# A graph network's second layer: edge lists of gathered blocks loaded by SyncE, doubled store buffers, later transposition

### What does this kernel compute?

```python
def ref0(x, W0, b0, W1, b1, W2, b2, edge_src, edge_dst):
    n, depth = x.shape[0], W0.shape[0]                 # depth is 2
    for i in range(depth):
        h_self = x @ W1[i] + b1[i]
        h_nb = x @ W0[i] + b0[i]
        agg = jax.ops.segment_sum(h_nb[edge_src], edge_dst, num_segments=n)
        x = jnp.concatenate([h_self, agg], axis=-1) @ W2[i] + b2[i]
        x = x / jnp.std(x, axis=-1, ddof=1, keepdims=True)
    return x

def ref1(x, edge_index, edge_attr, mW1, mb1, mW2, mb2, gW1, gb1, gW2, gb2, uW1, ub1, uW2, ub2, ln_g, ln_b):
    src, dst = edge_index
    edge_input = jnp.concatenate([x[src], edge_attr], axis=-1)
    messages = gelu(edge_input @ mW1 + mb1) @ mW2 + mb2
    gates = sigmoid(gelu(edge_input @ gW1 + gb1) @ gW2 + gb2)
    aggregated = jax.ops.segment_sum(messages * gates, dst, num_segments=x.shape[0])
    ...

h = jnp.maximum(layernorm(x), 0.0)
x = x + ref0(h, ...)
h = jnp.maximum(layernorm(x), 0.0)
return x + ref1(h, edge_index, edge_attr_32, ...)
```

### What does the change do?

In the second layer only: the two edge lists of a gathered block come by a plain DMA from SyncE, which reads the list's start from `z_idx` into a register; the plain DMA always reads a whole list, so the padded lists are longer (`PADS`). SyncE issues the next block's lists at the head of the second of the three steps, ahead of that step's dense halves, and only after a semaphore tells that the first pair of the current gathered block has been summed. GpSimd then issues gathers alone. The lists have a semaphore per buffer. The buffers `mid` and `pre_row` become two each, and the stores of `y_sum`, `mid` and `pre_row` have a semaphore per buffer, so a step's chain waits for the stores of two steps ago. In a dense step the transposition goes from after matmul 58 to after 66 and the table product from 76 to 82; those of a gathered block go from 64 to 74 and from 82 to 92.

```diff
--- before.py
+++ after.py
@@ -46,7 +46,7 @@
 GR = NG + 1
 HR = ND + 1
 ZROUNDS = (E - 1) // ZE + 1
-PADS = 64
+PADS = ZE
 assert NBODY * 6 + 2 == ND and sum(ZRUN) == ZP
 QUAD = 4
 QPB = WPB // QUAD
@@ -148,7 +148,7 @@
         neg_block = sb("neg_block", [P, NZ])
         z_first = sb("z_first", [P, NZ])
         z_now = sb("z_now", [P, NZ])
-        z_idx = sb("z_idx", [P, NZ], I32)
+        z_idx = sb("z_idx", [P, NZ + 1], I32)
         cb = nc.dram_tensor("cb", (CB_ROWS, 2), F32, kind="Internal").ap()
         e0_dram = nc.dram_tensor("e0_dram", (P, JC), I32, kind="Internal").ap()
         e0_flat = e0_dram.rearrange("p c -> (p c)").rearrange("(o e) -> o e", o=1)
@@ -912,6 +912,16 @@
             pool.indirect_dma_start(to_src, None, src_pad, at).then_inc(rec_in, 16)
             pool.indirect_dma_start(to_dst, None, dst_pad, at).then_inc(rec_in, 16)
 
+        def edge_pads(sp, reg, to_src, to_dst, z, rec_in):
+            sp.reg_load(reg, z_idx[0:1, bass.ds(z, 1)])
+            at = sp.snap(reg, min_val=0, max_val=E)
+            for to, table in ((to_src, src_pad), (to_dst, dst_pad)):
+                sp.dma_start(to, table[bass.ds(at, ZE), :].rearrange("(p t) o -> p (t o)", p=P)).then_inc(rec_in, 16)
+
+        def recs(r, b, h):
+            held = NBODY + 1 - h
+            return r * (32 * held) + (32 * b + 32)
+
         def edge_rows(pool, to, of_src, t, sem):
             return pool.indirect_dma_start(to, None, g_rows, bass.IndirectOffsetOnAxis(of_src[:, t:t + 1], axis=0))\
                 .then_inc(sem, 16)
@@ -1365,8 +1375,8 @@
                     return own.enter_context(nc.sbuf_tensor(tag + name, shape, dt))
 
                 y_in, y_sum = tmp("y_in", [DB, 2, D]), tmp("y_sum", [DB, 2, D])
-                x_row, mid, row = tmp("x_row", [DB, 2, D]), tmp("mid", [DB, D]), tmp("row", [DB, D])
-                pre_row, turned_s = tmp("pre_row", [DB, 2 * D]), tmp("turned_s", [D1, DB])
+                x_row, mid, row = tmp("x_row", [DB, 2, D]), tmp("mid", [DB, 2, D]), tmp("row", [DB, D])
+                pre_row, turned_s = tmp("pre_row", [DB, 2, 2 * D]), tmp("turned_s", [D1, DB])
                 stat, mean_var, std = tmp("stat", [DB, 6]), tmp("mv", [DB, 2]), tmp("std", [DB, 1])
                 stat2, mean_var2 = tmp("stat2", [DB, 6]), tmp("mv2", [DB, 2])
                 std2, shift = tmp("std2", [DB, 1]), tmp("shift", [DB, 1])
...
-                y_ready, x_ready, half_done = ([names(tag + f"{n}{k}")[0] for k in range(2)]
-                                                      for n in ("y_ready", "x_ready", "half_done"))
+                z_rec = [names(tag + f"z_rec{k}")[0] for k in range(2)]
+                y_ready, x_ready, half_done, y_out, mid_out, pre_out = (
+                    [names(tag + f"{n}{k}")[0] for k in range(2)]
+                    for n in ("y_ready", "x_ready", "half_done", "y_out", "mid_out", "pre_out"))
                 a_ready = [[names(tag + f"a_ready{k}{h}")[0] for h in range(2)] for k in range(2)]
                 block = own.enter_context(nc.Block())
 
@@ -1440,10 +1452,24 @@
                 @block.sync
                 def _(sp):
                     regs = [sp.alloc_register(f"{tag}e0_{k}") for k in range(TB)]
+                    z_reg = sp.alloc_register(f"{tag}z_at")
                     sp.sem_inc(part_out, 32)
+
+                    def block_runs(r, z, slot):
+                        sp.wait_ge(z_rel_done, r * NZ + z + 1)
+                        hold(sp)
+                        sp.wait_ge(z_done, r * (NZ * ZP) + (z * ZP + 1))
+                        hold(sp)
+                        edge_pads(sp, z_reg, z_src[:, slot, :], z_dst[:, slot, :], z, z_rec[slot])
 
                     def step(r, i, u, dense, chain, z):
                         d, n = 2 * i + u, r * ND + 2 * i + u
+                        if not chain:
+                            sp.wait_ge(moved, r + 1)
+                            hold(sp)
+                            block_runs(r, 0, 0)
+                        if z and z[2] == 1:
+                            block_runs(r, 2 * z[0] + z[1] + 1, 1 - z[1])
                         if not dense:
                             return
                         for h, (a, b) in enumerate(halves):
@@ -1477,24 +1503,13 @@
                 def _(pool):
                     rounds = rounds_dense(pool)
                     with pool.Fori(0, rounds) as r:
-                        pool.wait_ge(moved, r + 1)
-                        hold(pool)
-
-                        def block_runs(z):
-                            pool.wait_ge(z_rel_done, r * NZ + (z + 1))
-                            hold(pool)
-                            edge_runs(pool, z_src[:, z % 2, :], z_dst[:, z % 2, :], z, z_rec)
-
-                        block_runs(0)
                         for z in range(NZ):
-                            pool.wait_ge(z_rec, r * (32 * NZ) + (32 * z + 32))
+                            pool.wait_ge(z_rec[z % 2], recs(r, z // 2, z % 2))
                             hold(pool)
                             for t in range(ZT):
                                 pool.wait_ge(z_done, r * (ZP * NZ) + (ZP * z + (t + ZP) // 2 + 1))
                                 hold(pool)
                                 edge_rows(pool, z_got[:, t % ZP, :], z_src[:, z % 2, :], t, z_tile[t % ZP])
-                                if t == 20 and z + 1 < NZ:
-                                    block_runs(z + 1)
 
                 @block.vector
                 def _(dve):
@@ -1510,11 +1525,12 @@
                     dve.sem_inc(z_summed, 1)
                     dve.sem_inc(z_mid_done, 1)
                     dve.tensor_copy(z_now[:, :], z_first[:, :]).then_inc(z_now_set, 1)
+                    dve.memset(z_idx[:, NZ:NZ + 1], 0)
                     dve.wait_ge(z_now_set, 1)
-                    dve.tensor_copy(z_idx[:, :], z_now[:, :]).then_inc(moved, 1)
-
-                    def z_relative(at, z, h):
-                        dve.wait_ge(z_rec, at * 32 + 32)
+                    dve.tensor_copy(z_idx[:, 0:NZ], z_now[:, :]).then_inc(moved, 1)
+
+                    def z_relative(r, at, z, b, h):
+                        dve.wait_ge(z_rec[h], recs(r, b, h))
                         hold(dve)
                         dve.tensor_tensor(z_rel[:, :], z_dst[:, h, :],
                                           neg_block[:, bass.ds(z, 1)].broadcast_to([P, ZT]), ALU.add)\
@@ -1570,7 +1586,7 @@
                     def step(r, i, u, dense, chain, z):
                         at = r * NZ + (2 * z[0] + z[1]) if z else None
                         if z and z[2] == 0:
-                            z_relative(at, 2 * z[0] + z[1], z[1])
+                            z_relative(r, at, 2 * z[0] + z[1], z[0], z[1])
                         for j in runs(z) if z else []:
                             z_pair(at, j)
                         if not chain:
@@ -1581,7 +1597,7 @@
                         rows = rows_in(2 * i + u - 1)
                         dve.wait_ge(half_done[1], n + 2)
                         dve.wait_ge(y_ready[v], half * 16 + 16)
-                        dve.wait_ge(y_out, n * 16)
+                        dve.wait_ge(y_out[v], half * 16 + 16)
                         hold(dve)
                         dve.tensor_reduce(y_sum[0:rows, v, :], parts_of(p_y, rows, v), AX.X, ALU.add)\
                             .then_inc(y_used, 1)
@@ -1602,16 +1618,16 @@
                         dve.wait_ge(std_done, n + 1)
                         dve.reciprocal(std[0:rows, :], std[0:rows, :]).then_inc(rstd_done, 1)
                         dve.wait_ge(rstd_done, n)
-                        dve.wait_ge(mid_out, n * 16)
+                        dve.wait_ge(mid_out[v], half * 16 + 16)
                         dve.wait_ge(row_done, n)
                         dve.wait_ge(x_ready[v], half * 16 + 16)
                         hold(dve)
-                        dve.scalar_tensor_tensor(out=mid[0:rows, :], in0=y_sum[0:rows, v, :], scalar=std[0:rows, 0:1],
+                        dve.scalar_tensor_tensor(out=mid[0:rows, v, :], in0=y_sum[0:rows, v, :], scalar=std[0:rows, 0:1],
                                                  in1=x_row[0:rows, v, :], op0=ALU.mult, op1=ALU.add)\
                             .then_inc(mid_done, 1)
                         dve.wait_ge(mid_done, n + 2)
                         hold(dve)
-                        dve.bn_stats(stat2[0:rows, :], mid[0:rows, :]).then_inc(stat2_done, 1)
+                        dve.bn_stats(stat2[0:rows, :], mid[0:rows, v, :]).then_inc(stat2_done, 1)
                         dve.wait_ge(stat2_done, n)
                         dve.wait_ge(std2_done, n)
                         hold(dve)
@@ -1630,13 +1646,14 @@
                         if z and z[2] == 2:
                             z_shift_of(at)
                         if not dense:
-                            dve.wait_ge(z_rec, r * (32 * NZ) + 32 * NZ)
```

(58 more changed lines are left out.)

### What does the profiler show before the change?

How to read it: one execution, slowest core, us unless ns; L and a number is a source line. 1 busy time by engine, 2 the same in 40 slices (tenths; PEclk the granted TensorE clock), 3 DMA queues, 4 the chain that set the end, 5 groups by cost and what they waited for, 6 DMA issues and landing times.

```text
span 7219.5 us, 140400 instructions
## 1 busy us (share of the span) xinstructions
PE 6379.0 (88%) x37124; PEld 5527.4 (77%) x37125; DVE 3798.9 (53%) x14355; ACT 2504.0 (35%) x4837; POOL 4908.8 (68%) x4962
## 2 busy tenths in 40 slices
PE   1099999999988998987999999999999999999998
PEld 1088888888876766666888888888888888888887
DVE  7557787777622222224555555555555555555554
ACT  3056666666511111112233333333233323333333
POOL 1237777777447766656777777777777777777776
PEclk8569999999879999995555555555555555555555
DMA  4256565656578887873333333333333333333332
GB/s 152 87 161 216 212 217 212 216 209 216 181 244 277 284 278 267 272 242 90 94 95 94 94 94 94 94 94 94 94 94 94 94 95 94 94 94 94 94 94 79
DMA packets 497100, 1082.33 MB, mean 150 GB/s; under 512 B 263914, under 2 KB 356211, under 8 KB 457891
## 3 DMA queue, kind: packets, MB, share of 16 engines
q1 hardware_dynamic: 212030, 593.86, 23.3%
q0 software_dynamic: 211632, 454.72, 23.0%
q10 hardware_dynamic: 73074, 29.50, 1.5%
HBM read 778.73 MB, written 302.12 MB: 150 GB/s over the span
## 4 chain that ended last, share of the span: by engine, by line
POOL 41%; issue 13%; POOLq 0%; DMA 0%; PE 0%; DVE 0%; DVEq 0%; ACT 0%; SPq 0%; ACTq 0%
POOL g_got L1908 41%; POOLq L1904 0%; POOLq L180 0%; DMA g_idx<-idx_dram 0%; PE g_seg L2011 0%; DMA g_got<-rows_p,g_idx 0%; DMA g_x_row<-x_mid 0%; DMA out<-g_row 0%; DVEq L1917 0%; ACT L2035 0%; POOLq L1880 0%; DVE g_sums L1920 0%; SPq L429 0%; DVE g_row L2094 0%; PE g_node L1983 0%
## 5 line engine op out<-in xcount | busy, mean ns | idle before, releaser
L1908 POOL DMA_INDIRECT g_got<-rows_p,g_idx x3125 | 2958.0, 947 | 1021.8 <-issue 1021.8
L2001 PE MATMUL g_edge<-w_edge,g_attr 32*128 32x192 f32 (+2 forms) x7500 | 2360.1, 500 | 30.8 <-DMA g_attr<-in_edge_t 30.8
L2001 PEld LDWEIGHTS g_edge<-w_edge,g_attr 32*128 32x128 f32 x7500 | 2044.8, 327 | 98.2 <-issue 74.6
L2011 PEld LDWEIGHTS g_seg<-g_hot,g_msg 128*97 128x97 f32 x6250 | 1067.1, 280 | 571.4 <-DVE g_sums L1920 347.0
L2101 DVE TENSOR_TENSOR g_got<-g_got,g_edge 128x960 f32<-128x960 f32 x625 | 721.5, 1154 | 1440.9 <-DMA g_got<-rows_p,g_idx 1434.7
L2011 PE MATMUL g_seg<-g_hot,g_msg 128*97 128x32 f32 x6250 | 1143.0, 350 | 265.1 <-DVE g_sums L1920 254.6
L2046 ACT ACTIVATE g_got<-g_got 128x480 f32<-128x480 f32 x625 | 376.6, 603 | 2723.0 <-DVE g_got L2101 2723.0
L916 POOL DMA_INDIRECT a_z_got<-g_rows,a_z_src x816 | 969.8, 1189 | 304.7 <-issue 223.2
L882 ACT ACTIVATE blk<-a_build 128x784 bf16<-128x784 f32 x1184 | 966.5, 823 | 469.5 <-PE a_build L877 466.7
L1267 PE MATMUL a_y<-g,blk 128*128 128x288 bf16 x7252 | 1073.9, 287 | 0.2 <-ACT blk L882 0.2
L1715 PE MATMUL b_y<-g,blk 128*128 128x288 bf16 x7252 | 1007.4, 290 | 15.0 <-DMA blk<-blocks_a 15.0
(11 more groups left out here) (273 smaller groups left out, 4671.1 us busy)
## 6 DMA issues: line engine op xcount, KB each, us to landing
blocks_a<-blk SPq DMA_DIRECT2D x148, 1568.0 KB
blk<-blocks_a SPq DMA_DIRECT2D x148, 1568.0 KB
g_got<-rows_p,g_idx POOLq DMA_INDIRECT x3125
g_attr<-in_edge_t SPq DMA_DIRECT2D x625, 80.0 KB
g_rows<-g SPq DMA_DIRECT2D x38, 360.0 KB
a_z_got<-g_rows,a_z_src POOLq DMA_INDIRECT x816
b_z_got<-g_rows,b_z_src POOLq DMA_INDIRECT x816
y_rows<-t_own SPq DMA_DIRECT2D x38, 240.0 KB
```

The source lines that it names most:

```text
L1908: pool.indirect_dma_start(got[:, k, t * pitch:t * pitch + width], None, table, bass.IndirectOffsetOnAxis(idx[:, at:at + 1], axis=0))\
L2001: i = pe.matmul(p_edge[:, RING3[k], a:b], edge[:, k, t * P:(t + 1) * P], w_edge[:, a - first:b - first], start=True, stop=True)
L2011: i = pe.matmul(p_seg[:, 0:WIN], msg[:, k, t, :], hot[:, k, t, :], start=t == 0, stop=t == TPC - 1)
```

### How long did it take before?

| what | us |
|---|---|
| time, median of 3 (7229.26 to 7231.48) | 7229.49 |
| the profiled execution's own time | 7221.46 |
| its span | 7219.5 |
| second layer, first to last dense matmul (L1715) | 2050.6 to 3245.9 |
| TensorE waits in it for gathered rows (L907) | 95.4, 55 times |
| TensorE waits in it for one-hots (L907 for L902) | 15.7, 11 times |
| TensorE waits in it for the row to transpose (L1694) | 14.2, 27 times |
| gated pass, from about 3270 to the end | some 3950 |

### Did it help?

Faster: a run takes 1.6% less time than it did.

The changed kernel takes 7117.39 us (7114.68 to 7120.33) against 7230.07 us: a ratio of 0.9844, 95% interval 0.9827 to 0.9861. It is 113 us faster, where 65 us were forecast, and lies under the forecast range of 7130 to 7205 us. The profiled span went from 7219.5 to 7118.4 us, by 101 us; the profiled execution of the kernel before was itself some 9 us under that kernel's median, so the two traces show a little less than the 113 us. The second layer gave all of it: its dense matmuls ran from 2050.6 to 3245.9 us before (1195.3 us) and start at the same moment now (line L1732 is the L1715 of before).

A forecast was written before the change was run, and what follows sets the result against it. The prediction took TensorE as the floor in the second layer, busy 43.7 us of each 48.4 us block. Its terms, 60 + 20 - 15 = 65 us saved, gave 7165 us, range 7130 to 7205.

The forecast's parts named there:

- The lists in the stream of gathers: Second layer: with the edge lists on SyncE, gathers go 2.5 us earlier, cutting TensorE's waits by 60 us over 24 blocks.
- a floor: Second layer: TensorE is busy 43.7 us of each block's 48.4 us; only the remaining 4.7 us are waits.
- SyncE's wait: Second layer: waiting for a block's first sum bunches dense loads into the stretch where gathers are awaited; 15 us given back.
- The one-hots: Second layer: TensorE waits 15.7 us for one-hots; an earlier chain and later transposition should remove half.
- the freed chain: Second layer: second buffers start the chain earlier; with the later transposition, waits for transposed row and one-hots fall some 20 us.
- the third: Last term of the sum, second layer: 15 us given back for dense loads bunched by SyncE waiting for a block's first sum.
- the second: Middle term of the sum, second layer: some 20 us gained from second buffers and the later transposition.

### Why was the prediction wrong?

The main cause of the measured gain is two things in the second layer. The lists no longer stand between gathers that TensorE is about to need, and SyncE holds back a dense load until a gathered block's first pair, which leaves the DMA engines quiet when the loop's body starts again. With second buffers and later transposition in place, taking the lists off GpSimd shortened the layer by 71 us without the hold (1206.5 to 1135.0 us) and by 71 us with it (1161.5 to 1090.9 us). The hold shortened it by 45 us without the lists' move (1206.5 to 1161.5 us) and by 44 us with it (1135.0 to 1090.9 us). Second buffers and later transposition alone made it 11 us longer (1195.3 to 1206.5 us). 71 and 45 less 11 are 105 us, and the layer became 104.4 us shorter. Each length is from one trace. The ratios of the whole times give 70 and 69 us for the lists, 55 and 53 us for the hold and a loss of 11 us for second buffers and later transposition alone, with some 14 to 17 us of uncertainty on each of the first four, so they agree.

- **The lists in the stream of gathers: the mechanism was right.** The forecast had gathers go 2.5 us earlier and TensorE's waits for them fall by 60 us. With second buffers and later transposition in place and without the hold, moving the lists took these waits from 100.2 to 37.5 us, by 63 us; in the changed kernel they are 45.5 us against 95.4 us before, 50 us less. Moving the lists to another place in GpSimd's own order, where it stood idle, and changing nothing else, already gave 46 us.
- **The clock: a term left out.** The forecast counted each wait at its own length and took TensorE's busy time, 43.7 us of each block's 48.4 us, as a floor. In the changed kernel a block takes 44.2 us and TensorE is busy for some 42.4 us of it. TensorE's longer waits were, in many cases, followed by stretches at the lower clock: after one of 2.56 us, 5 us with a granted clock of 0.66, in which 30 matmuls were done instead of 43. Added up, the clock fell short by 23.8 us before and by 0.0 us after, where no wait for a gather was longer than 1.3 us.
- **SyncE's wait: the sign was wrong.** The forecast took 15 us off for it, since bunched dense loads would delay the gathers. Gathers that TensorE waited for landed a median 6.2 us after their issue with the bunching and 6.6 us without it (all else as changed), and no dense load came late; the waits for gathers were 8 us more with it. With only this wait added to a kernel whose lists were still on GpSimd, the time fell from 0.15% over the kernel before to 0.61% under it. The step that failed was reading the wait only from the burst behind it, and not from the quiet stretch ahead of it. In that stretch the loop's body starts again: VectorE stood 8.10 us there with the DMA engines busy and 4.55 us with them quiet, each time until 2 us after two packets on the DMA queue of instructions had landed, and TensorE's waits for one-hots went from 27.0 us to none. Between the changed kernel without and with this wait, one-hots gave 25.5 us and the clock 34.1 us, and gathers took 8 us; that is 52 us where the layer gained 44 us, and the difference is not resolved.
- **The one-hots: put down to the wrong cause.** The forecast took their 15.7 us for lateness of the chain, to be cured by second buffers. Second buffers and later transposition alone raised them to 27.0 us. They stem from VectorE's stand at the loop's head: 7.0 to 7.5 us at every second block, 0.24 us at the blocks between, as the timeline of the kernel before already shows.
- **The second buffers: worth nothing alone, and needed with the hold.** The forecast gave the freed chain some 20 us. Alone it was 0.15% slower. With the lists and the hold but the chain as before, a 48 KB store let go of its buffer 10.9 us after its issue, TensorE waited 149.0 us at the transposition, and the kernel was 0.68% slower than before. With second buffers and the old places of the transposition it was 1.4% faster than before. So the buffers carry this part, and the later place adds at most a little.
- **The sum.** The forecast had 60 us for the lists, 20 us for the freed chain and -15 us for SyncE's wait, 65 us in all. By the layer's lengths they were worth 71, -11 and 45 us, 105 us in all. The step that put the time under the forecast range is the third, 60 us off and of the wrong sign; the second missed by 31 us the other way, so that the total lies nearer than its terms is in part luck.

What stays open: why the freed chain alone makes VectorE's stand longer (7.0 to 7.5 us before, 7.6 to 8.3 us with it, at nearly the same load on the DMA engines, 0.86 and 0.88).

### What carries over to other kernels?

When a queue's order changes, look at the quiet stretch that a held transfer leaves as well as at the burst behind it: what waits there, a loop's head above all, can be worth more than the burst costs. A burst can lengthen the small stores that share the DMA engines, here from some 3 to some 10 us, so give each store whose buffer a chain reuses a second buffer before bunching large loads. Count a TensorE wait of 2 us and more at more than its length where the granted clock behind such waits is under 1: before, 14 falls of the clock cost 1.7 us each. Where an engine stands at a loop's head and waits for nothing that the timeline shows, look at the DMA queue of instructions in that stretch.

### What did the runs show of the hardware?

- After TensorE had stood 2.56 us the granted clock was 0.66 over the next 5 us, and 0.59 after a stand of 5.60 us; in the changed kernel, whose waits for gathers are 1.3 us at most, it was 1.00 in the second layer, read from 20 us after its first matmul on.
- VectorE stood at the loop's head 7.67 us with the DMA engines 0.89 busy and 4.55 us with them 0.27 busy. In all 88 such stands of the eight kernels (3.5 to 8.3 us) two packets of 8 KB passed on the DMA queue of instructions, and VectorE went on 1.9 to 2.1 us after the second.
- With the DMA engines at 1.01 (400 to 410 GB/s), a 48 KB store released its reader 10.9 us after its issue (8.7 to 12.3 us over 22 of them), where before the change one released it after 2.9 us (issued at 2610.27, reduction at 2613.18; DMA share 0.69; 2.9 to 4.6 us over 21). Gathers of the changed kernel, at a share of up to 1.00, landed a median 6.2 us after their issue, against 6.4 us before.
- The effects of the lists' move and of the hold added up almost exactly by the layer's lengths (71 and 71 us, 45 and 44 us), although both act on TensorE's waits and clock in the same layer.
